# Attention scaling: one reciprocal for a product of four deviations, and the value scaled two pairs of tiles behind

**Trace summary.** The page is one execution under the profiler, slowest core; times in us unless marked ns, Lnnn a source line. Parts: engine busy times, 40 slices in busy tenths (PEclk is TensorE's granted clock), DMA queues, the critical chain, the costliest instruction groups (busy, mean ns, idle before and its releaser), DMA issues. The chain is left out here.

```text
span 2558.6 us, 116307 instructions
## 1 busy us (share of the span) xinstructions
PE 2482.0 (97%) x46240; PEld 2400.6 (94%) x46240; DVE 1792.3 (70%) x5625; ACT 1221.5 (48%) x2611; POOL 339.3 (13%) x461
## 2 busy tenths in 40 slices
PE   2999999999999999999999999999999999999998
PEld 1399999999999999999999999999999999998985
DVE  7966666666666666677666666666666666777996
ACT  0766663222233333377666652222333333576977
POOL 1520000000000000065100000000000000544445
PEclk9999999999999999999999999999999999999999
DMA  7720001222450000097600002222800000340006
GB/s 275 213 56 0 0 0 42 61 62 62 93 51 0 0 5 0 0 263 165 193 9 0 0 22 61 62 62 62 103 0 0 0 0 0 98 132 1 4 4 264
DMA packets 324014, 155.12 MB, mean 61 GB/s; under 512 B 155473, under 2 KB 319826, under 8 KB 319826
## 3 DMA queue, kind: packets, MB, share of 16 engines
q1 hardware_dynamic: 321600, 153.41, 23.6%
q10 hardware_dynamic: 2322, 0.53, 0.1%
HBM read 70.00 MB, written 50.33 MB: 47 GB/s over the span
## 5 line engine op out<-in xcount | busy, mean ns | idle before, releaser
L964 PE MATMUL banks<-x_row,w_taps 128*64 128x124 f32 (+2 forms) x40640 | 2181.6, 270 | 7.0 <-DVE x_row L1236 3.2
L964 PEld LDWEIGHTS banks<-x_row,w_taps 128*64 128x64 f32 x40640 | 2179.2, 137 | 9.2 <-issue 4.7
L1245 DVE SCALAR_TENSOR_TENSOR x_row<-banks,sweep_nbias,biased_row 128x128 f32<-128x128 f32 x2032 | 713.1, 351 | 699.0 <-PE banks L964 668.3
L709 ACT ACTIVATE biased_row<-state,sweep_bias 128x256 f32 (+1 forms) x762 | 512.3, 673 | 1026.6 <-DVE state L1248 597.4
L705 ACT ACTIVATE biased_row<-state,aff,gn_a 128x64 f32 (+1 forms) x1016 | 364.7, 429 | 180.3 <-DVE state L1254 177.0
L1248 DVE SCALAR_TENSOR_TENSOR state<-banks,sweep_nbias,biased_row 128x128 f32 (+1 forms) x1016 | 443.0, 436 | 0.0
L593 POOL TENSOR_TENSOR state<-state,stripe_a 128x256 f32<-128x256 f32 x96 | 66.9, 734 | 1965.8 <-DVE state L1248 1945.2
L1254 DVE SCALAR_TENSOR_TENSOR state<-banks,sweep_nbias,biased_row 128x64 f32 (+1 forms) x1016 | 237.3, 275 | 0.1
L1254 DVE SCALAR_TENSOR_TENSOR turn_ring<-banks,sweep_nbias,biased_row 128x64 f32<-128x64 f32 x1016 | 237.2, 275 | 0.0
L1029 PE MATMUL banks<-stripe_b,state 64*64 64x112 f32 x2048 | 92.2, 320 | 0.0
L1029 PEld LDWEIGHTS banks<-stripe_b,state 64*64 64x64 f32 x2048 | 82.3, 245 | 9.8 <-issue 9.8
(11 more groups left out here) (151 smaller groups left out, 932.9 us busy)
## 6 DMA issues: line engine op xcount, KB each, us to landing
state<-turn_ring SPq DMA_DIRECT2D x512, 64.0 KB, 1.9
resid<-state SPq DMA_DIRECT2D x94, 256.0 KB, 3.8
state<-x_in SPq DMA_DIRECT2D x16, 1024.0 KB, 20.8
stripe_a<-resid SPq DMA_DIRECT2D x32, 512.0 KB, 5.4
stripe_b<-resid SPq DMA_DIRECT2D x32, 512.0 KB, 5.4
out_y<-state SPq DMA_DIRECT2D x16, 1024.0 KB, 3.9
res<-resid SPq DMA_DIRECT2D x32, 256.0 KB, 7.2
resid<-state SPq DMA_DIRECT2D x16, 512.0 KB, 6.5
```

The costliest lines, as they stand in the source:

```text
L709: nc.scalar.activation(as_cells(n, biased_row[:, k, :, :]), cells(n, slice(0, B), i, k, g), ACT.Identity, bias=sweep_bias[:, n:n + 1]).the ...
L964: last = nc.tensor.matmul(out_ps[blk, :, lo:hi], w_taps[:, n % 2, s, blk], x_row[c][src][:, :, s + lo - EDGE:s + hi - EDGE], start=at == 0 ...
L1245: nc.vector.scalar_tensor_tensor(x_row[c][par][:], ps, nb, br, ALU.max, ALU.add).then_inc(row_ready[c], 1)
```

**Timings so far.**

| what | in the profile |
|---|---|
| busy share of the span | PE 97%, DVE 70%, ACT 48%, POOL 13% |
| granted clock of TensorE, mean | 0.997 |
| stage of keys and values | about 2350 to 2490 us |
| start of two neighbouring value scalings (L1389) | 2422.93 and 2427.05 us: 4.12 us per pair |
| VectorE per pair, mean of one | sum of squares 2.01 us, reciprocal 0.94 us, scaling of the value 1.30 us |
| reciprocal of 128x64 instead of 128x128 | 0.55 us |
| TensorE in one pair | bias 0.68 us, products of one tile 1.45 and 1.40 us, Gram products of one tile 0.65 us |

**Task.**

```python
def _layernorm(t, w, b):
    mean = t.mean(-1, keepdims=True)
    std = jnp.std(t, axis=-1, ddof=1, keepdims=True)
    return w * ((t - mean) / (std + EPS)) + b
...
q, k, v = jnp.split(qkv, 3, axis=-1)
k = _layernorm(k, kln_w, kln_b)
v = _layernorm(v, vln_w, vln_b)
kv = jnp.einsum('bhnd,bhne->bhde', k, v) / N
av = jnp.einsum('bhnd,bhde->bhne', q, kv)
```

**Change tried.** The 128 products of a pair of tiles (64 for each tile) are multiplied once more, low half by high half, by GpSimd. VectorE inverts the 64 results. GpSimd multiplies each inverse with the high half and with the low half, which gives back the inverses of the two factors. VectorE's order becomes: sum of pair k, scaling of pair k - 2, reciprocal of pair k - 1; it was: sum of pair k, reciprocal and scaling of pair k - 1. GpSimd's order is: the tails and products of pair k, then the back multiplication of pair k - 1. The lag of the Gram products (6 tiles) and the number of slots (6) and of bank pairs (3) stay.

```diff
--- before.py
+++ after.py
@@ -141,12 +141,19 @@
         sdev = by_tiles(spent_taps, SUM_SLOTS * GROUPS, GROUPS)
         dprod = by_tiles(spent_taps, 2 * SUM_SLOTS * GROUPS, GROUPS // 2)
 
+        spent_turns = turn_ring[:].rearrange("p k s g b w -> p (k s g b w)")[:, 0:2 * GROUPS].rearrange("p (v i k n) -> p v i k n", v=2, i=2, k=2)
+        dpair, rpair = ([spent_turns[:, v, i, :, :] for i in range(2)] for v in range(2))
+
         def two_of(n):
             return next(i for i, (first, count) in enumerate(TWOS) if first <= n < first + count)
 
         def in_slots(ap, two, slots):
             first, count = TWOS[two]
             return ap[:, first % slots:first % slots + count]
+
+        def halves_of(ap, two):
+            sides = in_slots(ap, two, SUM_SLOTS)
+            return sides[:, :, 0:GROUPS // 4], sides[:, :, GROUPS // 4:GROUPS // 2]
 
         gram_one = sq[0][:, 0, 0:4 * P].rearrange("p (b n) -> p b n", b=B)
         gram_sb = sb("gram_sb", [P, B, C])
@@ -234,7 +241,9 @@
         deviation_ready = sem("deviation_ready")
         tails_ready = sem("tails_ready")
         scale_product_ready = sem("scale_product_ready")
+        factors_ready = sem("factors_ready")
         inverse_ready = sem("inverse_ready")
+        inverses_parted = sem("inverses_parted")
         v_scaled = sem("v_scaled")
         gram_done = sem("gram_done")
         gram_copied = sem("gram_copied")
@@ -546,7 +555,22 @@
                                         EPS, None, ALU.add).then_inc(tails_ready, 1)
                 pool.wait_ge(tails_ready, two + 1)
                 nc.gpsimd.tensor_tensor(in_slots(dprod, two, SUM_SLOTS).rearrange("p k (u h) -> p (k u) h", h=HEADS),
-                                        tail[:, :, 0, :], tail[:, :, 1, :], ALU.mult).then_inc(scale_product_ready, 1)
+                                        tail[:, :, 0, :], tail[:, :, 1, :], ALU.mult).then_inc(factors_ready, 1)
+                pool.wait_ge(factors_ready, two + 1)
+                if two >= 2:
+                    pool.wait_ge(inverse_ready, two - 1)
+                low, high = halves_of(dprod, two)
+                nc.gpsimd.tensor_tensor(dpair[two % 2][:, 0:count, :], low, high, ALU.mult).then_inc(scale_product_ready, 1)
+
+            def inverses(two):
+
+                count = TWOS[two][1]
+                pool.wait_ge(inverse_ready, two + 1)
+                low, high = halves_of(dprod, two)
+                by_low, by_high = halves_of(rkv, two)
+                inverse = rpair[two % 2][:, 0:count, :]
+                nc.gpsimd.tensor_tensor(by_low, high, inverse, ALU.mult)
+                nc.gpsimd.tensor_tensor(by_high, low, inverse, ALU.mult).then_inc(inverses_parted, 1)
 
             def scale_wide():
 
@@ -600,6 +624,9 @@
 
             for two in range(len(TWOS)):
                 tails(two)
+                if two:
+                    inverses(two - 1)
+            inverses(len(TWOS) - 1)
 
             scale_x()
 
@@ -1376,13 +1403,19 @@
                                         sq[first // 2 % 2][:, first % 2:first % 2 + count, :].rearrange("p k (g e) -> p (k g) e", e=HU),
                                         axis=AX.X, op=ALU.add).then_inc(group_sums_ready, 1)
 
-            def kv_scale(two):
+            def kv_invert(two):
 
                 first, count = TWOS[two]
                 dve.wait_ge(scale_product_ready, two + 1)
+                if two >= 2:
+                    dve.wait_ge(inverses_parted, two - 1)
+                nc.vector.reciprocal(rpair[two % 2][:, 0:count, :], dpair[two % 2][:, 0:count, :]).then_inc(inverse_ready, 1)
+
+            def kv_multiply(two):
+
+                first, count = TWOS[two]
                 by = in_slots(rkv, two, SUM_SLOTS)
-                nc.vector.reciprocal(by, in_slots(dprod, two, SUM_SLOTS)).then_inc(inverse_ready, 1)
-                dve.wait_ge(inverse_ready, two + 1)
+                dve.wait_ge(inverses_parted, two + 1)
                 dve.wait_ge(kv_copied, first + count)
                 v = in_slots(gram_kv, two, KV_SLOTS)[:, :, :, 1, :, :].rearrange("p k u h e -> p (k u) h e")
                 by = by.rearrange("p k (u h) -> p (k u) h", h=HEADS).unsqueeze(3).to_broadcast([P, count * 2 * PARTS, HEADS, HD])
@@ -1390,9 +1423,13 @@
 
             for two in range(len(TWOS)):
                 kv_sum(two)
+                if two > 1:
+                    kv_multiply(two - 2)
                 if two:
-                    kv_scale(two - 1)
-            kv_scale(len(TWOS) - 1)
+                    kv_invert(two - 1)
+            kv_multiply(len(TWOS) - 2)
+            kv_invert(len(TWOS) - 1)
+            kv_multiply(len(TWOS) - 1)
 
             dve.wait_ge(gram_done, KV_TILES)
             dve.wait_ge(gram_copied, 1)
```

**Effect.** The kernel now needs 2.9% more time.

The changed kernel takes 2634.63 us (median of 4 runs, 2631.39 to 2636.32) against 2559.6 us before; the ratio is 1.0294, 95% interval 1.0283 to 1.0306. That is 75 us more. It lies in the predicted range, 9 us under the predicted 2644 us.

The account below looks back on a forecast made before the run. The prediction took a loop over GpSimd, 6.9 us per pair instead of 4.12, to bound the stage of keys and values. 81 us for 29 pairs and about 4 us for the first, summed as 84, gave 2644 us, range 2620 to 2662.

Parts of the forecast that it names:

- The reciprocal can bring at most 3 us, as TensorE is nearly full: Keys and values stage: 0.39 us off VectorE's reciprocal gives at most about 0.1 us per pair, 3 us in all.
- Square, sum, scaling, Gram products and the next products close a loop of 6.2 us: Keys and values stage: delayed scaling closes a loop through TensorE's order and VectorE's sum, some 6.2 us per pair with waits.
- GpSimd closes a longer loop of 6.9 us, which sets the time, as it gives the inverses of a pair back only after the work for the next pair: Keys and values stage: from scaling to scaling over GpSimd takes 6.9 us, as inverses follow the next pair's tails.
- three small multiplications: Links of the GpSimd loop in the keys and values stage, taken as near 0.42 us each.
- 0.3 us of handovers: Term of the GpSimd loop, from one scaling to the next: some 0.3 us for handovers, within its 6.9 us.
- 81 us for 29 pairs: Keys and values stage: 2.8 us more than 4.12 us per pair for 29 pairs, 81 us.
- 4 us more for the first pair: Start of the keys and values stage: the first pair costs about 4 us more.
- The drain at the end: End of the keys and values stage: the drain loses little either way.
- The way not to be slower, slots and banks absorbing the later scaling: Keys and values stage: only VectorE's relief shows, about 2557 us; chance 0.04 for within 0.2%, 0.03 for faster.

**Why the prediction was right in direction and mechanism, and where its sizes were off.**

**The main cause.** The value of a pair is scaled only after the sum of the pair two further on, while the Gram products that need it lie only 6 tiles behind. TensorE works in its fixed order and holds the products of the next tile behind those Gram products; their square and sum are what the next scaling waits for. That closes a loop of 6.1 to 6.2 us per pair, and up to 6.9 us where TensorE's clock was lower, where all engines together had needed 4.12. The later scaling alone, with the old reciprocal and nothing new on GpSimd, took 2626.9 us against 2558.2 us before. The whole change with Gram products 8 tiles behind and 8 slots took 2561.7 us, and with each pair scaled right behind its reciprocal it took 2571.6 us. So about 69 of the 75 us belong to the scaling two pairs behind at a lag of 6 tiles.

**The reciprocal can bring at most 3 us, as TensorE is nearly full.** Right, and on the high side: TensorE was busy for 50.00 of 50 us before, so there was nothing to gain. In the whole change with Gram products 8 tiles behind and 8 slots VectorE was busy for 43.2 to 43.9 us of 50 instead of 49.6, and the step stayed at 4.12 us.

**Square, sum, scaling, Gram products and the next products close a loop of 6.2 us.** Right: 6.13 us at full clock with the later scaling alone, by its parts 1.26 from the scaling to the Gram products, 0.51 to the products, 1.47 to the square, 0.95 to the sum, 1.94 to the scaling.

**GpSimd closes a longer loop of 6.9 us, which sets the time, as it gives the inverses of a pair back only after the work for the next pair.** This step failed by its size. The loop is there, and in the changed kernel it ends within 0.03 us of the other: 6.24 us. From start to start it is 1.28 us scaling, 0.76 Gram products, 0.85 copy, 0.50 root, 1.20 epsilon, 0.73 product, 0.28 and 0.28 for the next two, and 0.36 for the last until the scaling begins. The prediction had taken 0.42 us for each of the three small multiplications, the row of a single tile's product; they are 0.28 us apart. That is about half of the 0.65 us. The other half is the 0.3 us of handovers that it added on top: its links for Gram products, copy, root, epsilon, product and scaling make 5.3 us, and from start to start the same six measured 5.32 us with all handovers in them. With GpSimd's order turned round the kernel still took 2625.6 us, 67 us above the one before it on the same chip (2558.2 us) instead of 75, and of the 5.5 us between the two profiled spans 3.5 lay at the end of the stage and not in the steps: the two loops are nearly of one length, and removing one leaves the other. The time near the predicted one is thus no proof of the loop that was named as the one that sets it.

**81 us for 29 pairs.** The 29 steps cost 69.7 us more than before. They would have cost 61 at 6.24 us each; the rest, about 8 us, is a term that the prediction did not have. In the changed kernel steps of 6.22 to 6.88 us stand side by side, and in the long ones TensorE is slow:

```profile
2452.99 1.13 PE L1069 MATMUL banks<-res 64*64 64x64 f32 x32 [1.89 <-DVE res L1422]
2453.90 1.74 PE L1056 MATMUL banks<-stripe_b,state 64*64 64x112 f32 x32
```

The same Gram products took 0.69 us and the same products 1.39 us one pair earlier, behind nearly the same wait (1.87 us). The windows of the two pairs, the earlier first (us, then busy us and instructions of PE, PEld, DVE, ACT, POOL, then granted clock, DMA share, GB/s):

```profile
2445.48:2451.72 6.24, 4.35 (x132) 3.79 (x132) 3.71 (x4) 3.96 (x6) 2.65 (x5) 1.00 0.01 3
2451.72:2458.60 6.88, 5.37 (x132) 4.81 (x132) 3.63 (x4) 3.57 (x6) 2.67 (x5) 0.75 0.01 2
```

The granted clock is 1.00 in the pair of 6.24 us and 0.75 in the pair of 6.88 us, a mean of the two levels (2.4 and 1.2 GHz, 1.00 and 0.5). The later scaling alone showed the same: steps of 6.13 to 6.87 us, and a mean clock of 0.86. The two misses, a loop taken 0.65 us too long and a clock taken as steady, have opposite signs, 19 us too much and 8 us too little, and it is luck that they make the total look better than its parts.

**4 us more for the first pair.** The first scaling came 9.11 us after the first sum instead of 6.60, 2.5 us more. The drain at the end cost 1.0 us more; the prediction had taken it for next to nothing. The printed terms of its sum, 81 and 4 us, make 85 where it says 84, which changes nothing.

**The way not to be slower, slots and banks absorbing the later scaling.** It did not come, because with 6 slots and a lag of 6 tiles the weight loads of the Gram products began only 0.08 us after the scaling ended. With 8 of each they did absorb it (2561.7 us against 2558.2 before), but VectorE's relief brought nothing.

**What to carry to other kernels.**

When a stage is moved later in one engine's order, follow the tile that it feeds into the in-order queue of the next engine: if the products behind it feed the stage that now stands ahead, the lag is no slack but a loop, and its length is the sum of its links, whatever each engine's busy share (here TensorE 75%, VectorE 56%). A deeper software pipeline then needs its consumer's lag and its buffers deepened in the same change, here from 6 tiles to 8. And relief on an engine that is full brings nothing where the engine beside it is full too, as TensorE and VectorE were here.

**What the runs showed of the hardware that was not expected.**

- In the changed kernel TensorE's granted clock fell to 0.86 on average with waits for the scaling of no more than 2.2 us, once in every pair of 6.2 to 6.9 us, with TensorE busy for 37.6 of 50 us. In the kernel with the factoring but without the lag, with 48.1 of 50 us busy, it stayed at 1.00.
- Three small multiplications of 128x64 on GpSimd follow each other at 0.28 us, though each is shown with 0.32 us. The Trainium skill, Perfetto Trace Analysis, section GPSIMD Engine Instruction, says to time GpSimd by the spacing of starts and not by the shown duration. The trace agrees.
- Where the scaling on VectorE and the epsilon on GpSimd ran side by side, mostly the one that began second took longer, and by unequal amounts; an epsilon that began first took 1.11 to 1.37 us. Apart from each other the scaling of 128x1024 took 1.22 us and the epsilon 1.11 to 1.12 us. In the kernel with 8 slots an epsilon that began 0.05 us after the scaling took 2.16 us, and the scaling 1.23. In the kernel with the factoring but without the lag the scaling began 0.07 us after the epsilon and took 1.44 us, and the epsilon 1.14. The rows are from the kernel with 8 slots:

```profile
2378.77 1.23 DVE L1423 TENSOR_TENSOR res<-res,stripe_a 128x1024 f32<-128x1024 f32 x1 [0.64 <-POOL stripe_a L574]
2378.82 2.16 POOL L555 TENSOR_SCALAR res<-w_taps 128x256 f32<-128x256 f32 x1
```
